# V products by column halves, and six gather slots instead of four, in a six-stage transformer kernel on one core

## The chip, the cores and the metric

The kernel runs on one core of one Trainium2 chip. The metric is the device time of one execution in microseconds (us), from the first to the last instruction of the core with what lies around them. Three timed runs of the kernel before gave a median of 2261.88 us (2260.9 to 2269.76). The profiled execution, from which every row below comes, took 2273.79 us with a span of 2272.1 us.

The engines are named as in the profile: PE is the matrix engine (PEld its weight loads), DVE the vector engine, ACT the scalar engine, POOL the general-purpose engine, SP the one that here only issues transfers.

## The reference

Input x has 4 sequences of 1024 tokens with 128 features. Six stages follow, each with a layer norm ahead and a residual sum behind:

```
x = x + 0.5 * L0_ffn(layernorm(x))      # FP6 block quantisation of x and the weight, one 128x128 product
x = x + L0_attn(layernorm(x))           # a second layer norm, QKV, 16 heads of width 8, softmax, projection
x = x + 0.5 * L0_ffn(layernorm(x))
x = x + 0.5 * L1_ffn(layernorm(x))      # experts, see below
x = x + L1_attn(layernorm(x))           # as L0_attn, with no norm of its own
x = x + 0.5 * L1_ffn(layernorm(x))

# L1_attn, per head:  softmax(q k^T / sqrt(8)) v       over all 1024 keys
# L1_ffn:  probs = softmax(x @ gate_w.T) over 8 experts
#          g, m = top_k(probs of one expert over the tokens of its sequence, k = 2 * 1024 / 8 = 256)
#          h    = gelu(x[m] @ w1[e]) @ w2[e]          # 128 -> 512 -> 128
#          out[m] += g * h                             # scatter-add, tokens may be picked by several experts
```

All of it is in float32 in the reference.

## The kernel before

Each engine runs its own program; they meet only at semaphores. The stages run in the order ffn 0, attention 0, ffn 1, experts 0 ("moe"), attention 1, experts 1.

**Attention (stages 2 and 5).** Two heads make a pair; 4 sequences times 16 heads are 32 pairs per stage. Queries and keys are split into bf16 parts, so that one head has 48 rows; the two heads of a pair lie at partitions 0 and 64. A pair is worked through in 16 units (`UNITS_A`), unit `u` being one head and one tile of 128 queries or keys.

In each unit PE does two different things for two different places. `maximum_scores` (L713, two products of 512 columns into two of the banks 0 to 3) makes the scores of 128 queries by 1024 keys for a unit that is 8 units ahead, and DVE reduces them to the row maximum in one instruction of 1024 columns (L1098). `key_scores` (L719, two products of 512 columns into a ring of three banks) makes the transposed scores of the present unit, with the maximum subtracted by three added rows; ACT takes their exponential (L601, one instruction per 512 columns) into float32 tiles. A score product may overwrite banks only when DVE has reduced the unit two before (`a_free`) and, in the ring of three, when ACT has finished the product three before (`c_free`).

The product with V, `with_v` (L723 to L732), takes the exponentials of a key tile of both heads. Its four products (two heads times two halves of the queries) have 16 output rows each and lie side by side in four column groups of the array, accumulating over 8 key tiles into one bank (7). It runs once every second unit, `LAG` = 2 key tiles behind the scores; so the last two key tiles of a pair are done in units 0 and 2 of the next one. After that ACT copies bank 7 out (L576, in unit 3), and PE waits for it (`u_evac`) in unit 4. Once a pair, in unit 11 (`TURN`), PE turns the maxima of the next pair (L737), which POOL has split into parts (L345 to L351).

PE, ACT and DVE have the first four pairs and the last four written out and the middle 24 in a loop of four pairs per pass.

**Experts (stages 4 and 6).** After the routing (DVE and PE, up to L1244, which writes the token indices), 32 units `v` (4 sequences times 8 experts, 256 tokens each) go through five steps:

- POOL `gather(v)` (L301): two indirect transfers of 128 rows from DRAM into slot `v % 4` of `xg`.
- PE `turn_rows(v)` (L894) waits for these (`rows_in`) and transposes; DVE copies to SBUF (L1252).
- PE `hidden(v)` (L905), ACT gelu (L630), PE `back(v)` (L916). PE's order per step `w` is `turn_rows(w + 2)`, `hidden(w + 1)`, `back(w)`.
- DVE `weighted(w)` (L1261) multiplies by the probability, which was gathered with the row, into slot `w % 4` of `yg`. It waits until the sum of unit `w - 4` has landed (`added`).
- POOL `add(v)` (L306): two indirect transfers that add the rows to DRAM. It waits for `y_ready(v)`, and for the sum of the same sequence two units before.

POOL issues four gathers first and then, per unit, the two transfers of `add(v)` and the two of `gather(v + 4)`. SP brings the weights of an expert for two units at a time, into two slots (L463, L464), once `back` has finished with the slot.

Of the kernel before, what the change touches and what calls it, by code (L numbers as in the profile page):

```python
# [12 lines left out]
def build(nc, x_in, attn0_w, attn0_wo, ffn_w, attn1_w, attn1_wo, bias_cols, gate_w, w1, w2, bias_rows, out, upto=6):  # L13
# [3 lines left out]
    P = 128  # L17
    B, N, D = x_in.shape
# [18 lines left out]
    LAG = 2  # L37
# [7 lines left out]
    with ctx:  # L45
# [50 lines left out]
        def bank(k, n=1):  # L96
            return PS[:, 512 * k:512 * (k + n)]
# [45 lines left out]
        xg = R5[:, o:o + 4 * CT * ROW].rearrange("p (r c d) -> p r c d", r=4, c=CT)  # L143
        o += 4 * CT * ROW
# [29 lines left out]
        U = sems("unit", "x_full", "x_ready", "h_full", "h_ready", "y_full", "y_ready", w_in=2, rows_in=4, added=B, x_back=B)  # L174
# [57 lines left out]
        def _(pool):  # L232
# [31 lines left out]
            for kind, n in STAGES:  # L264
# [26 lines left out]
                if kind == "moe":  # L291
# [7 lines left out]
                    def gather(v):  # L299
                        for c in range(CT):  # L300
                            nc.gpsimd.indirect_dma_start(out=xg[:, v % 4, c, :], out_offset=None, in_=hd[:, :],  # L301
                                                         in_offset=column(v, c)).then_inc(U["rows_in"][v % 4], 16)
# [10 lines left out]
                    for v in range(4):  # L313
                        gather(v)
                    pool.wait_ge(G["x_out"], 16 * (n + 1))
                    for v in range(UNITS):
                        b, e = unit(v)
                        pool.wait_ge(U["y_ready"], n * UNITS + v + 1)
                        if e:
                            pool.wait_ge(U["added"][b], 16 * CT * (n * E + e))  # L320
                        add(v)
                        if v + 4 < UNITS:
                            gather(v + 4)
# [319 lines left out]
        def _(pe):  # L643
# [38 lines left out]
            def attention(a, k):  # L682
# [40 lines left out]
                def with_v(s, kt):  # L723

                    for j in range(4):
                        i, h = j // 2, j % 2
                        last = nc.tensor.matmul(  # L727
                            bank(AV_BANK)[32 * j:32 * j + 16, :],
                            VL[:, s, (kt * 2 + i) * 16:(kt * 2 + i) * 16 + 16],
                            exps_of(kt, i)[:, h * HALF:(h + 1) * HALF],  # L730
                            start=kt == 0, stop=kt == TB - 1, tile_position=(0, 32 * j))
                    last.then_inc(S["av_done"], 1)  # L732
# [7 lines left out]
                def step(it, s, first=False, pairs_ahead=2, has_t=True):  # L740
# [4 lines left out]
                    for u in range(UNITS_A):  # L745
# [19 lines left out]
                        if u % 2 == 0:  # L765
                            if kt >= LAG:
                                if kt == LAG and not (first and s == 0):
                                    pe.wait_ge(S["u_evac"], p)
                                pe.wait_ge(S["c_free"], place(p, fill_of(2 * (kt - LAG) + 1, 1, has_t)) + 1)
                                with_v(s, kt - LAG)  # L770
                            elif not (first and s == 0):
                                pe.wait_ge(S["c_free"], place(p - 1, fill_of(2 * (kt + TB - LAG) + 1, 1)) + 1)
                                with_v((s + 3) % 4, kt + TB - LAG)
# [36 lines left out]
            def moe(n, k):  # L810
# [78 lines left out]
                def turn_rows(v):  # L889
                    pe.wait_ge(U["rows_in"][v % 4], 16 * CT * ((n * UNITS + v) // 4 + 1))  # L890
                    if v >= 2:
                        pe.wait_ge(U["x_ready"], n * UNITS + v - 1)
                    for c in range(CT):
                        last = nc.tensor.transpose(bank(2 + v % 2)[:, c * P:(c + 1) * P], xg[:, v % 4, c, 0:D], idf[:])  # L894
                    last.then_inc(U["x_full"], 1)
# [43 lines left out]
        def _(dve):  # L939
# [200 lines left out]
            def moe(n, k):  # L1140
# [113 lines left out]
                def weighted(v):  # L1254
# [5 lines left out]
                    for c in range(CT):  # L1260
                        ins = nc.vector.tensor_scalar(yg[:, v % 4, c, :], bank(v % 2)[:, c * D:(c + 1) * D],  # L1261
                                                      xg[:, v % 4, c, D + e:D + e + 1], 0.5, ALU.mult, ALU.mult)
# [59 lines left out]
```

## Time and profile before

| | before |
|---|---|
| median of three runs | 2261.88 us |
| the profiled execution, its span | 2273.79 us, 2272.1 us |
| granted PE clock, mean over the span | 0.875 |
| busy, share of the span | PE 80%, DVE 75%, ACT 56%, POOL 20% |
| L1098 in attention 0, first start to last | 131.4 to 762.5 us, 512 instructions |
| L1098 in attention 1, first start to last | 1258.6 to 1881.5 us, 512 instructions |
| experts 0, first gather to end of the last sum's issue | 967.21 to 1210.04 us |
| experts 1, first gather to end of the last sum's issue | 2023.58 to 2266.60 us |

The shares of the span are means over stages with different limits, so each stage is to be read by itself. The busy time of PE is that of pipelined instructions whose ends are modelled: several overlap, and the start of the next one says more than the length of one. "Idle before" is the time that an engine stood still ahead of an instruction, with what ended it; "issue" there means that the profile shows nothing that it waited for. A granted clock of 1.00 is PE's full 2.4 GHz, 0.50 is 1.2 GHz.

### The profile page before, as it was taken

What the parts mean: (1) busy time and instruction counts of PE and PEld (TensorE: products, weight loads), DVE (VectorE), ACT (ScalarE), POOL (GpSimd) and SP (SyncE); (2) the same over time, 40 slices, a digit from 0 to 9 for tenths busy, and PEclk for the clock granted to TensorE, in tenths of its full rate; (3) what the DMA queues carried; (4) which work ended last, traced back from release to release, by engine and by line L of the source; (5) the groups of instructions that cost most, each with busy time, mean ns of one, the idle gap of its engine ahead of it and who ended that gap; (6) DMA issues with size and microseconds to landing.
All of it is one profiled execution on the core that took longest, in us unless ns stands there. A gap on an engine that the chain in (4) does not pass through costs nothing.

```text
span 2272.1 us, 37757 instructions
## 1 busy us (share of the span) xinstructions
PE 1817.8 (80%) x11985; PEld 703.1 (31%) x11985; DVE 1710.4 (75%) x2339; ACT 1282.9 (56%) x2442; POOL 457.6 (20%) x567
## 2 busy tenths in 40 slices
PE   3679999999999857356666799999999999436665
PEld 1411222222222134255654112222222213335555
DVE  8899999999999996811117999999999998751111
ACT  2438888888888822011114388888888886101111
POOL 5110000000000020066763000000000000016766
PEclk9769999999999955578878699999999999567788
DMA  1025101111111103034343151111111111303433
GB/s 48 24 70 199 38 31 33 34 36 36 35 34 45 45 21 92 4 63 74 65 92 88 49 188 37 36 35 35 35 34 34 31 60 45 95 21 65 74 73 51
DMA packets 127016, 125.22 MB, mean 55 GB/s; under 512 B 21811, under 2 KB 87987, under 8 KB 126902
## 3 DMA queue, kind: packets, MB, share of 16 engines
q1 hardware_dynamic: 104374, 106.55, 15.1%
q0 software_dynamic: 22528, 17.32, 5.7%
q8 instruction: 51, 0.84, 0.2%
q14 instruction: 63, 0.52, 0.1%
HBM read 64.06 MB, written 50.59 MB: 50 GB/s over the span
## 4 chain that ended last, share of the span: by engine, by line
PE 41%; DVE 24%; issue 16%; POOL 12%; ACT 4%; DMA 2%; DVEq 0%; ACTq 0%; POOLq 0%
PE ps L727 14%; PE ps L713 13%; DVE mx L1098 13%; PE ps L719 5%; POOL out_dram L306 4%; POOL row_sums L306 4%; POOL r L301 4%; ACT r L601 3%; DVE hn L989 2%; PE ps L837 1%; PE ps L905 1%; PE ps L678 1%; PE ps L676 1%; DMA r<-token_rows,r 1%; PE ps L805 1%
## 5 line engine op out<-in xcount | busy, mean ns | idle before, releaser
L1098 DVE TENSOR_REDUCE mx<-ps 128x1 f32<-128x1024 f32 x1024 | 1206.8, 1220 | 52.2 <-PE ps L713 41.9
L601 ACT ACTIVATE r<-ps 128x512 f32<-128x512 f32 x2048 | 1058.6, 603 | 146.5 <-PE ps L719 143.6
L719 PE MATMUL ps<-ql,kl 51*128 51x512 bf16 x2048 | 676.5, 386 | 23.0 <-ACT r L601 17.8
L713 PE MATMUL ps<-kl,ql 48*128 48x512 bf16 x2048 | 624.9, 395 | 46.9 <-DVE ps L1093 13.2
L727 PE MATMUL ps<-r 128*16 128x512 f32 x4096 | 540.9, 600 | 0.0
L630 ACT ACTIVATE r<-ps 128x1024 f32<-128x1024 f32 x64 | 65.6, 1024 | 533.1 <-PE ps L905 533.1
L713 PEld LDWEIGHTS ps<-kl,ql 48*128 48x128 bf16 x2048 | 142.1, 94 | 675.6 <-DVE mx L1098 637.4
L345 POOL CAST mp<-mx 128x16 bf16<-128x16 f32 x64 | 13.6, 212 | 1194.5 <-DVE mx L1098 1194.5
L1261 DVE TENSOR_SCALAR r<-ps,r 128x128 f32<-128x128 f32 x128 | 39.0, 346 | 240.9 <-PE ps L916 240.9
L719 PEld LDWEIGHTS ps<-ql,kl 51*128 51x128 bf16 x2048 | 151.7, 93 | 210.8 <-ACT r L601 207.0
L301 POOL DMA_INDIRECT r<-token_rows,r x128 | 127.1, 993 | 280.7 <-DVE r L1244 242.2
L905 PE MATMUL ps<-r 128*128 128x256 f32 x512 | 168.1, 488 | 0.0
L894 PE MATMUL ps<-idf,r 128*128 128x128 f32 x128 | 35.1, 366 | 164.1 <-DMA r<-token_rows,r 164.1
L1252 DVE COPY r<-ps 128x256 f32<-128x256 f32 x64 | 27.1, 423 | 169.9 <-PE ps L894 169.8
L916 PEld LDWEIGHTS ps<-r 128*128 128x128 f32 x1024 | 135.6, 206 | 5.6
L653 PE MATMUL ps<-idf,hn 128*128 128x128 f32 x193 | 42.1, 366 | 115.4 <-POOL hn L289 61.8
L916 PE MATMUL ps<-r 128*128 128x128 f32 x1024 | 133.1, 287 | 0.0
L905 PEld LDWEIGHTS ps<-r 128*128 128x128 f32 x512 | 124.7, 256 | 21.2
L306 POOL DMA_INDIRECT out_dram<-r x64 | 102.1, 1596 | 58.2 <-DVE r L1261 35.5
L306 POOL DMA_INDIRECT row_sums<-r x64 | 102.2, 1597 | 57.8 <-DVE r L1261 43.2
L727 PEld LDWEIGHTS ps<-r 128*16 128x16 f32 x4096 | 67.0, 94 | 119.1 <-issue 114.5
L837 PE MATMUL ps<-r,ones 128*128 128x32 bf16 x736 | 32.8, 190 | 58.6 <-DVE r L1187 54.5
(138 smaller groups left out, 1133.1 us busy)
## 6 DMA issues: line engine op xcount, KB each, us to landing
r<-in_w_dram SPq DMA_DIRECT2D x64, 256.0 KB, 3.2
ql<-q_parts SPq DMA_DIRECT2D x128, 96.0 KB
kl<-k_parts SPq DMA_DIRECT2D x128, 96.0 KB
r<-r SPq DMA_DIRECT2D x64, 128.0 KB
contexts<-r SPq DMA_DIRECT2D x256, 32.0 KB
r<-contexts SPq DMA_DIRECT2D x32, 256.0 KB, 3.3
q_parts<-r SPq DMA_DIRECT2D x8, 768.0 KB, 3.5
k_parts<-r SPq DMA_DIRECT2D x8, 768.0 KB, 5.6
```

Of the source, the lines that this page charges most:

```text
L301: nc.gpsimd.indirect_dma_start(out=xg[:, v % 4, c, :], out_offset=None, in_=hd[:, :], in_offset=column(v, c)).then_inc(U["rows_in"][v % 4] ...
L306: nc.gpsimd.indirect_dma_start(out=total, out_offset=column(v, c), in_=yg[:, v % 4, c, :], in_offset=None, compute_op=ALU.add).then_inc(U[ ...
L601: nc.scalar.activation(exps_of(kt, i)[:, h * HALF:(h + 1) * HALF], ring_bank(c), ACT.Exp).then_inc(S["c_free"], 1)
L630: nc.scalar.activation(hid[:, v % 2, :, :].rearrange("p f c -> p (f c)"), bank(4 + 2 * (v % 2), 2), ACT.Gelu).then_inc(U["h_ready"], 1)
L713: return nc.tensor.matmul(bank(2 * (u % 2) + h), QL[rows_of, slot, qt * P:(qt + 1) * P], KL[rows_of, slot, h * HALF:(h + 1) * HALF], start ...
L719: nc.tensor.matmul(ring_bank(c), KL[rows_of, slot, kt * P:(kt + 1) * P], QL[rows_of, slot, h * HALF:(h + 1) * HALF], start=True, stop=True ...
L727: last = nc.tensor.matmul(bank(AV_BANK)[32 * j:32 * j + 16, :], VL[:, s, (kt * 2 + i) * 16:(kt * 2 + i) * 16 + 16], exps_of(kt, i)[:, h * ...
L837: last = nc.tensor.matmul(dst.rearrange("p (b e) -> p b e", b=B), ones[:], by_tile(flags, j), start=j == 0, stop=j == TB - 1)
L905: last = nc.tensor.matmul(bank(4 + 2 * r, 2)[:, f * CAP:(f + 1) * CAP], w1b[:, w % 2, f * P:(f + 1) * P], xgT[:, r, :], start=True, stop=True)
L916: last = nc.tensor.matmul(bank(r)[:, c * D:(c + 1) * D], hid[:, r, f, c * P:(c + 1) * P], w2b[:, w % 2, f, :], start=f == 0, stop=f == FT - 1)
L989: last = nc.vector.tensor_scalar(Hn[:, t, :], src[:, t, :], MEAN[:, t:t + 1], SCALE[:, t:t + 1], ALU.subtract, ALU.mult)
L1098: nc.vector.tensor_reduce(mx[:, par, i * TB + qt:i * TB + qt + 1], bank(2 * (u % 2), 2), AX, ALU.max, negate=True).then_inc(S["a_free"], 1)
```

## The change

Attention: `with_v` takes a list of parts. A part is one half of the columns (256 of 512) of each of the four products. In units 4 to 15 of a pair, an even unit issues part 0 of the key tile two behind and the odd unit after it part 1. The two key tiles left over from the pair before are issued as part 0 in unit 0, part 1 in unit 1, and both parts in unit 2; unit 3 has none. `av_done` is counted after part 1. Each product of 512 columns is so two of 256, with a weight load each.

Experts: `xg` has six slots (`GATHERS`), counted on over both stages; POOL issues six gathers first and then `gather(v + 6)` behind `add(v)`.

```diff
-        xg = R5[:, o:o + 4 * CT * ROW].rearrange("p (r c d) -> p r c d", r=4, c=CT)
-        o += 4 * CT * ROW
+        GATHERS = 6
+        xg = R5[:, o:o + GATHERS * CT * ROW].rearrange("p (r c d) -> p r c d", r=GATHERS, c=CT)
+        o += GATHERS * CT * ROW
...
-        U = sems("unit", ..., w_in=2, rows_in=4, added=B, x_back=B)
+        U = sems("unit", ..., w_in=2, rows_in=6, added=B, x_back=B)
...
                     def gather(v):
                         for c in range(CT):
-                            nc.gpsimd.indirect_dma_start(out=xg[:, v % 4, c, :], out_offset=None, in_=hd[:, :],
-                                                         in_offset=column(v, c)).then_inc(U["rows_in"][v % 4], 16)
+                            nc.gpsimd.indirect_dma_start(out=xg[:, (n * UNITS + v) % GATHERS, c, :], out_offset=None, in_=hd[:, :],
+                                                         in_offset=column(v, c)).then_inc(U["rows_in"][(n * UNITS + v) % GATHERS], 16)
...
-                    for v in range(4):
+                    for v in range(GATHERS):
                         gather(v)
                     pool.wait_ge(G["x_out"], 16 * (n + 1))
                     for v in range(UNITS):
...
                         add(v)
-                        if v + 4 < UNITS:
-                            gather(v + 4)
+                        if v + GATHERS < UNITS:
+                            gather(v + GATHERS)
...
-                def with_v(s, kt):
-
-                    for j in range(4):
-                        i, h = j // 2, j % 2
-                        last = nc.tensor.matmul(
-                            bank(AV_BANK)[32 * j:32 * j + 16, :],
-                            VL[:, s, (kt * 2 + i) * 16:(kt * 2 + i) * 16 + 16],
-                            exps_of(kt, i)[:, h * HALF:(h + 1) * HALF],
-                            start=kt == 0, stop=kt == TB - 1, tile_position=(0, 32 * j))
-                    last.then_inc(S["av_done"], 1)
+                def with_v(s, kt, parts=(0, 1)):
+
+                    for part in parts:
+                        at = slice(part * HALF // 2, (part + 1) * HALF // 2)
+                        for j in range(4):
+                            i, h = j // 2, j % 2
+                            last = nc.tensor.matmul(
+                                bank(AV_BANK)[32 * j:32 * j + 16, at],
+                                VL[:, s, (kt * 2 + i) * 16:(kt * 2 + i) * 16 + 16],
+                                exps_of(kt, i)[:, h * HALF:(h + 1) * HALF][:, at],
+                                start=kt == 0 and part == 0, stop=kt == TB - 1 and part == 1,
+                                tile_position=(0, 32 * j), skip_group_check=True)
+                    if 1 in parts:
+                        last.then_inc(S["av_done"], 1)
...
-                        if u % 2 == 0:
-                            if kt >= LAG:
-                                if kt == LAG and not (first and s == 0):
-                                    pe.wait_ge(S["u_evac"], p)
+                        if kt >= LAG:
+                            if u == 2 * LAG and not (first and s == 0):
+                                pe.wait_ge(S["u_evac"], p)
+                            if u % 2 == 0:
                                 pe.wait_ge(S["c_free"], place(p, fill_of(2 * (kt - LAG) + 1, 1, has_t)) + 1)
-                                with_v(s, kt - LAG)
-                            elif not (first and s == 0):
+                            with_v(s, kt - LAG, (u % 2,))
+                        elif not (first and s == 0) and u < 2 * LAG - 1:
+                            if u % 2 == 0:
                                 pe.wait_ge(S["c_free"], place(p - 1, fill_of(2 * (kt + TB - LAG) + 1, 1)) + 1)
-                                with_v((s + 3) % 4, kt + TB - LAG)
+                            with_v((s + 3) % 4, kt + TB - LAG, (0, 1) if u == 2 * LAG - 2 else (u % 2,))
...
                 def turn_rows(v):
-                    pe.wait_ge(U["rows_in"][v % 4], 16 * CT * ((n * UNITS + v) // 4 + 1))
+                    g, r = divmod(n * UNITS + v, GATHERS)
+                    pe.wait_ge(U["rows_in"][r], 16 * CT * (g + 1))
```

The places where PE and DVE read `xg` take the new slot number in the same way.

## Rows read from the trace of the kernel before

**Rows 1.** The page's costliest groups: busy, mean ns | idle before, releaser.
```profile
L1098 DVE TENSOR_REDUCE mx<-ps 128x1 f32<-128x1024 f32 x1024 | 1206.8, 1220 | 52.2 <-PE ps L713 41.9
L727 PE MATMUL ps<-r 128*16 128x512 f32 x4096 | 540.9, 600 | 0.0
```
**Rows 2.** Windows: PE, PEld, DVE, ACT, POOL busy, PE clock, DMA share, GB/s.
```profile
1450.00:1600.00 150.00, 146.40 (x996) 32.79 (x996) 144.86 (x124) 132.74 (x262) 6.66 (x32) 1.00 0.10 32
1050.00:1100.00 50.00, 34.44 (x182) 30.20 (x182) 6.54 (x19) 7.17 (x7) 35.24 (x28) 0.83 0.40 69
```
**Rows 3.** Timeline of DVE, attention 1: start, us, instruction, idle before.
```profile
1411.38 7.12 DVE L1098 TENSOR_REDUCE mx<-ps 128x1 f32<-128x1024 f32 x6 [0.22 <-PE ps L713]
1418.69 11.89 DVE L1098 TENSOR_REDUCE mx<-ps 128x1 f32<-128x1024 f32 x10 [0.19 <-PE ps L713]
1430.89 7.12 DVE L1098 TENSOR_REDUCE mx<-ps 128x1 f32<-128x1024 f32 x6 [0.31 <-PE ps L713]
```
**Rows 4.** Timeline of PE and PEld, attention 1, two units.
```profile
1420.43 0.09 PEld L713 LDWEIGHTS ps<-kl,ql 48*128 48x128 bf16 x1 [0.85 <-DVE mx L1098]
1420.66 0.38 PE L713 MATMUL ps<-kl,ql 48*128 48x512 bf16 x1
1421.10 0.09 PEld L713 LDWEIGHTS ps<-kl,ql 48*128 48x128 bf16 x1 [0.56 <-DVE mx L1098]
1421.52 0.39 PE L719 MATMUL ps<-ql,kl 51*128 51x512 bf16 x1
1421.84 1.05 PE L727 MATMUL ps<-r 128*16 128x512 f32 x8
1422.82 0.39 PE L713 MATMUL ps<-kl,ql 48*128 48x512 bf16 x1
```
**Rows 5.** Timeline, attention 1: ACT's copy of bank 7, and PE's turn.
```profile
1427.81 0.60 ACT L576 ACTIVATE r<-ps 128x512 f32<-128x512 f32 x1
1437.40 0.23 PE L737 MATMUL ps<-idb,mp 128*128 128x128 bf16 x1
```
**Rows 6.** The chain in order of time, attention 0, where a pass of the loop begins.
```profile
315.88 1.91 issue
```
**Rows 7.** Timeline of DVE, attention 0, the same place.
```profile
319.57 1.23 DVE L1098 TENSOR_REDUCE mx<-ps 128x1 f32<-128x1024 f32 x1 [0.95 <-PE ps L713]
```
**Rows 8.** Timeline of POOL, experts 0: first gather, last of the first eight, units 0, 1.
```profile
967.21 1.17 POOL L301 DMA_INDIRECT r<-token_rows,r  x1 [102.94 <-DVE r L1244]
976.22 0.95 POOL L301 DMA_INDIRECT r<-token_rows,r  x1 [0.30 <-issue]
983.26 1.63 POOL L306 DMA_INDIRECT row_sums<-r  x1 [6.09 <-DVE r L1261]
...
987.08 1.02 POOL L301 DMA_INDIRECT r<-token_rows,r  x1 [0.30 <-issue]
...
989.69 1.62 POOL L306 DMA_INDIRECT row_sums<-r  x1 [0.30 <-DMA row_sums<-r]
```
**Rows 9.** Timeline of POOL: last sum of experts 0; first and last of experts 1.
```profile
1208.48 1.56 POOL L306 DMA_INDIRECT row_sums<-r  x1 [0.30 <-issue]
...
2041.50 1.62 POOL L306 DMA_INDIRECT out_dram<-r  x1 [8.10 <-issue]
...
2265.05 1.55 POOL L306 DMA_INDIRECT out_dram<-r  x1 [0.30 <-issue]
```
**Rows 10.** Waits in 1010 to 1215 us: us in total, times, longest.
```profile
PE ps L894 <- DMA r<-token_rows,r: 64.5, 20, 7.9
```
**Rows 11.** The page's transfer issues: count, median us to landing.
```profile
r<-token_rows,r POOLq DMA_INDIRECT x128, 2.6
```
**Rows 12.** Timeline of PE, experts 0: a unit at full clock, then hidden at half.
```profile
981.87 1.89 PE L905 MATMUL ps<-r 128*128 128x256 f32 x8
983.60 1.95 PE L916 MATMUL ps<-r 128*128 128x128 f32 x16
```
**Rows 13.** The chain in order of time, experts 0, half clock.
```profile
1109.73 3.41 PE ps L905 x8
```

More of the change, by code:

```diff
@@ L173, in build @@
               for n in range(upto > 3 and 1 + (upto > 5))]
-        U = sems("unit", "x_full", "x_ready", "h_full", "h_ready", "y_full", "y_ready", w_in=2, rows_in=4, added=B, x_back=B)
+        U = sems("unit", "x_full", "x_ready", "h_full", "h_ready", "y_full", "y_ready", w_in=2, rows_in=6, added=B, x_back=B)
         UNITS = B * E
@@ L893, in turn_rows @@
                     for c in range(CT):
-                        last = nc.tensor.transpose(bank(2 + v % 2)[:, c * P:(c + 1) * P], xg[:, v % 4, c, 0:D], idf[:])
+                        last = nc.tensor.transpose(bank(2 + v % 2)[:, c * P:(c + 1) * P], xg[:, r, c, 0:D], idf[:])
                     last.then_inc(U["x_full"], 1)
@@ L1261, in weighted @@
                         ins = nc.vector.tensor_scalar(yg[:, v % 4, c, :], bank(v % 2)[:, c * D:(c + 1) * D],
-                                                      xg[:, v % 4, c, D + e:D + e + 1], 0.5, ALU.mult, ALU.mult)
+                                                      xg[:, (n * UNITS + v) % GATHERS, c, D + e:D + e + 1], 0.5, ALU.mult, ALU.mult)
                     ins.then_inc(U["y_ready"], 1)
```

## The prediction

> **What bounds the kernel now.** I read the costliest groups first, then one stage of each kind: busy times by windows, the timeline of the engine that stands closest to full, and who waits for whom there.
>
> In attention the windows show DVE busy 144.86 of 150 us at full PE clock, PE 146.40 by a count that overlaps itself, ACT 132.74 [rows 2]. The timeline of DVE settles it: it reduces without a gap except twice in a pair of 16 units. Ten reductions take 11.89 us and six take 7.12, so one starts 1.19 us after the other, and the two gaps are 0.19 and 0.22 to 0.31 us [rows 3]. A pair is thus 16 x 1.19 = 19.0 us of DVE and 0.5 us of waiting for PE's scores; over the whole kernel these waits are 41.9 us for 1024 reductions [rows 1]. So attention is bound by DVE to 97%, and PE can give back at most those gaps.
>
> Where the gaps come from is seen on PE. The reader should follow two units: weights and scores from 1420.43, a wait for DVE until 1421.10, the last key scores at 1421.52, the block of V products at 1421.84, and the next scores at 1422.82 [rows 4]. The block holds PE for 0.98 us in one piece, every second unit. Right after it two units of scores stand queued. One gap comes where ACT puts its copy of bank 7 between exponentials (0.60 us), the other where PE adds the turn (0.23 us) [rows 5]: in both PE reaches a 0.98 us block late, and DVE runs dry behind it.
>
> In attention 0 there is more. At the start of a pass of the loop the chain shows 1.91 us of "issue" between two exponentials, though nothing is waited for [rows 6], and DVE then stands idle for 0.95 us [rows 7]. From first to last reduction attention 0 takes 631.1 us and attention 1 622.9 (the table); I put the 8 us between them down to these stalls. The change does not touch ACT's code, so I leave them in.
>
> In the experts neither PE nor DVE is full: PE 34.4 us of 50, POOL 35.2 [rows 2]. On POOL's timeline one unit is 983.26 to 989.69, or 6.43 us: 3.82 for the two sums, 2.61 for the two gathers, each with 0.30 us between the instructions [rows 8]. But from the first sum at 983.26 to the last, ending 1208.48 + 1.56 = 1210.04, it takes 226.8 us [rows 8, 9], where 28 units with gathers and 4 without (two sums at 1.56 + 0.30 each, 3.72) would be 28 x 6.43 + 4 x 3.72 = 194.9. So 32 us are waits of POOL. The waits show PE idle for 64.5 us in 20 waits until gathered rows land [rows 10]. It is a ring: `y_ready(v)`, POOL sums `v` and gathers `v + 4`, these land, PE transposes them at the head of step `v + 2`, and only then comes `back(v + 2)`. With four slots the ring closes every two units.
>
> **Experts, the change.** With six slots `turn_rows(v + 6)` heads step `v + 4`, so the ring closes every four units. Its length: the issue of sums and gathers 6.43 us, landing 2.6 [rows 11], a PE step and DVE's products. A PE step is hidden and back: 1.89 + 1.95 us less overlap, 3.7 with the transposes at full clock [rows 12]; at half clock hidden alone is 3.41 [rows 13], so a step is some 7.5. With under 1 us for DVE this makes 14 to 18 us for four units, and POOL needs 4 x 6.43 = 25.7. POOL is the bound with 8 to 12 us to spare, so its waits go. What is late next is POOL itself.
> The sum: POOL starts with 12 gathers where it had 8. The eight take 967.21 to 977.17 [rows 8]; four more, at 0.95 + 0.30, end at 982.2, before the first sum at 983.26, whose wait of 6.09 us hides them. In experts 1 the wait is 8.10 us [rows 9], room enough. If that cover were gone, it would cost 5 us a stage. Then 26 units with gathers and 6 without: 26 x 6.43 + 6 x 3.72 = 189.5 us, to 1172.8 instead of 1210.0: 37 us. In experts 1 the first sum starts at 2041.50 and the last ends at 2266.60 [rows 9], 225.1 against 189.5: 36 us. Behind the last gather POOL needs just 3.7 us a unit, about PE's step, and PE leads by two or three units; I take off 2 us a stage for it. **Gain: 70 us**, at best 74. Lower bound: PE stays at half clock. A step of 7.5 us against 6.43 would cost 26 x 1.1 = 28 us a stage, a gain of 16. I do not take it, since PE at half clock has no gap left in such a step, and the windows show the clock at 0.83 on average with PE waiting in turns [rows 2]; a few slow steps are absorbed by the lead.
> The waits: `turn_rows` waits for another slot, `add` and `weighted` as before. The sum of unit `v - 4` that DVE waits for is then over 25 us old.
>
> **Attention, the change.** The total of columns stays. Per two units PE issues 16 V instructions of 256 columns for 8 of 512, and enters and leaves the block twice. No row shows a block of 256 columns in four column groups. Elsewhere eight float32 products of 256 columns take 983.60 - 981.87 = 1.73 us from start to start, 0.216 each, and sixteen of 128 take at most 1.95, 0.12 each [rows 12]: the time goes with the columns, and twice as many instructions add nothing by themselves. The eight instructions of a block run four side by side, so they are two streams of 512 columns, 2 x 0.43 = 0.86 of the 0.98 us; 0.12 to 0.13 are fill and exit. Entry shows as 1421.52 to 1421.84, 0.32 us, against 0.23 between two score products (1420.43 to 1420.66) [rows 4]: 0.09. So a half block is 0.43 + 0.13 = 0.56, and a unit of PE is 2 x 0.22 for the scores (two heads side by side), 0.09 and 0.56: 1.09 us. DVE takes 1.19. Every unit fits, by 0.10 us; today two units take 0.88 + 0.09 + 0.98 = 1.95 of 2.38. The change spends 0.22 of 0.43 us of PE's slack and buys an even spread.
> What it does to the gaps: in unit 4, after ACT's copy, PE has 0.56 us to do and not 0.98, and unit 3 has nothing; the turn in unit 11 falls between two half blocks. DVE tolerates a PE that is late by one reduction less the scores' own 0.7 us, 0.48. Unit 2 has both halves, 0.44 + 0.09 + 0.98, late by 0.3: within 0.48. I expect both gaps to shrink to 0.1 us or nothing. There are 64 pairs with 0.5 us, 32 us; I take **a gain of 27**. The 1.91 us stalls stay.
> Ends: at best all 41.9 less 8, 34. At worst entry and exit cost twice what I take, 0.22 more a unit: 1.31 against 1.19 is 0.12 x 16 x 64 = 123 us lost. The nearest row is the block itself with its 0.13, so I stay near the first end.
>
> Sum: -70 - 27 = -97 us. On the profiled execution 2273.8 - 97 = 2177; the median of the runs is 11.9 us lower, and I expect the same difference there: 2261.9 - 97 = **2165 us**.
>
> A rule speaks against this half. The Trainium skill, TensorEngine Tiling (Array Packing), Key Properties, says that a change of the tiling mode (not just of the tile) drains TensorE. The change doubles these. The trace agrees that there is a drain, with the 0.09 and 0.13 us above; the page gives no price, and only one above 0.16 us a switch in each direction would turn the sum.
>
> **Rivals.**
> - *Only the gathers pay.* Units of PE come out at about 1.19, the gaps stay or move: attention within 8 us of before, 2262 - 70 = 2192. For it: only 0.10 us of slack, in a chain with ACT's ring of three. Against: unit 3 is free of V products and lets PE catch up once a pair.
> - *PE's code.* A loop pass has 4 x (64 score products, 64 V products, one turn), 516 products and as many weight loads; then 772 of each. If PE can't hold these, it stalls at the start of each pass, as ACT seems to in attention 0 by 1.91 us [rows 6]. Less DVE's tolerance 1.5 us; five returns in each of two stages: 15 us, 2180. The Trainium skill, Runtime: NRT & Kernel Launch, Instruction fetch mechanics, says that PE holds 2048 instructions, the others 512, and that a taken branch to a page no longer held stalls; by its figures the new pass still fits, narrowly. No row shows PE stalled at a return.
> - *PE slow in the experts.* The clock keeps falling in gaps, and half of the 28 us a stage is lost: 2165 + 28 = 2193.
> - *Slower.* The switch between row groups and column groups costs 0.3 us more per half block than the 0.22 taken for entry and exit. A unit of PE becomes 1.39, PE the bound, 0.20 x 16 x 64 = 205 us lost, 70 gained: 2262 + 135 = 2397. It turns slower than before from 0.17 us more per unit. Against: today's entry and exit are in the rows at their price.
>
> **How the numbers follow.** Forecast 0.62, only the gathers 0.17, PE's code 0.08, slow PE in the experts 0.08, slower 0.03, something else in between 0.02. Best case 2262 - 74 - 34 = 2154, with some run-to-run spread 2147; above, the range takes in the rivals at 2180 to 2193 and some more: 2147 to 2202. 0.5% is about what a measurement tells from no change. Faster 0.96, same 0.01, slower 0.03.
>
> **What would show it.** Right: POOL in the experts at 6.4 us a unit with idle of 0.30 only; PE's waits for gathered rows under a third; the last sum's end 189 to 192 us after the first one's start; DVE in attention at 19.0 to 19.2 us a pair, its gaps under 0.2; V blocks of 8 with 0.56 us to the next scores. Wrong: waits of POOL for DVE's products remain (another ring), or the next scores come 0.65 us or more after a V block starts, or a new gap of 1 us or more at returns of PE's loop.

## The result and the profile after

The changed kernel takes 2155.56 us (median of 4 runs, 2150.65 to 2165.06) against 2262.96 us before, a ratio of 0.9525 with a 95% interval of 0.9485 to 0.9566: 107 us faster. The forecast was 2165 us, in the range 2147 to 2202. The profiled execution took 2165.06 us with a span of 2163.3, so 108.8 us less span than before. Where they went:

| stage | before | after | gain | forecast |
|---|---|---|---|---|
| attention 0, first to last reduction start | 631.1 | 611.0 | 20.1 | 27 for both |
| attention 1, the same | 622.9 | 617.0 | 5.9 | |
| experts 0, first sum's start to last sum's end | 226.8 | 188.8 | 38.0 | 35 |
| experts 1, the same | 225.1 | 188.85 | 36.3 | 35 |
| all else, by difference | 566.2 | 557.65 | 8.5 | 0 |

**Experts.** POOL's timeline after, in experts 0: first gather, the last of the first twelve, and the sums and gathers of unit 0 and 1, then the last sum (start, us, instruction, idle before).

```profile
942.39 1.17 POOL L302 DMA_INDIRECT r<-token_rows,r  x1 [98.68 <-DVE r L1251]
...
956.38 0.94 POOL L302 DMA_INDIRECT r<-token_rows,r  x1 [0.30 <-issue]
958.85 1.63 POOL L307 DMA_INDIRECT row_sums<-r  x1 [1.53 <-DVE r L1268]
960.79 1.58 POOL L307 DMA_INDIRECT row_sums<-r  x1 [0.30 <-issue]
962.68 1.02 POOL L302 DMA_INDIRECT r<-token_rows,r  x1 [0.30 <-issue]
964.00 0.98 POOL L302 DMA_INDIRECT r<-token_rows,r  x1 [0.30 <-issue]
965.28 1.62 POOL L307 DMA_INDIRECT row_sums<-r  x1 [0.30 <-DMA row_sums<-r]
...
1146.10 1.55 POOL L307 DMA_INDIRECT row_sums<-r  x1 [0.30 <-issue]
```

The four added gathers ate the wait ahead of the first sum, 1.53 us where 6.09 stood [rows 8]. From there on every instruction follows its forerunner by 0.30 us: no wait for products is left. The period of a unit is still 6.43 us. PE's waits for gathered rows have become shorter in total, but not by the two thirds that I wrote. This is the waits view of 945 to 1150 us, of the kernel after:

```profile
PE ps L901 <- DMA r<-token_rows,r: 54.3, 24, 5.7
```

It was 64.5 us in 20 [rows 10]. PE still waits there, as I read it because it now runs ahead until it stands at the next gather; it no longer holds up POOL. A wait of an engine that is not the bound says nothing by itself.

**Attention.** DVE's timeline after, in attention 1, over one pass of PE's loop:

```profile
1358.34 14.84 DVE L1105 TENSOR_REDUCE mx<-ps 128x1 f32<-128x1024 f32 x13 [0.21 <-PE ps L714]
1376.82 1.22 DVE L1105 TENSOR_REDUCE mx<-ps 128x1 f32<-128x1024 f32 x1 [3.64 <-PE ps L714]
1378.88 1.23 DVE L1105 TENSOR_REDUCE mx<-ps 128x1 f32<-128x1024 f32 x1 [0.84 <-PE ps L714]
1380.83 1.23 DVE L1105 TENSOR_REDUCE mx<-ps 128x1 f32<-128x1024 f32 x1 [0.73 <-PE ps L714]
1382.41 69.73 DVE L1105 TENSOR_REDUCE mx<-ps 128x1 f32<-128x1024 f32 x61 [0.35 <-PE ps L714]
```

Two things were not expected. Sixty-one reductions run without a gap in 69.73 us, 1.143 us each, where I had taken 1.19 for the least that DVE can do [rows 3]. And once in four pairs it stands for 3.64 us, then twice for some 0.8. There are five such places in each attention.

Single reductions show the first. The timelines of DVE, kernel before and then after:

```profile
1419.84 1.22 DVE L1098 TENSOR_REDUCE mx<-ps 128x1 f32<-128x1024 f32 x1
1421.08 1.22 DVE L1098 TENSOR_REDUCE mx<-ps 128x1 f32<-128x1024 f32 x1
1422.22 1.21 DVE L1098 TENSOR_REDUCE mx<-ps 128x1 f32<-128x1024 f32 x1
1423.46 1.23 DVE L1098 TENSOR_REDUCE mx<-ps 128x1 f32<-128x1024 f32 x1
```

```profile
1420.18 1.21 DVE L1105 TENSOR_REDUCE mx<-ps 128x1 f32<-128x1024 f32 x1
1421.32 1.22 DVE L1105 TENSOR_REDUCE mx<-ps 128x1 f32<-128x1024 f32 x1
1422.45 1.21 DVE L1105 TENSOR_REDUCE mx<-ps 128x1 f32<-128x1024 f32 x1
1423.58 1.21 DVE L1105 TENSOR_REDUCE mx<-ps 128x1 f32<-128x1024 f32 x1
```

Before, starts were 1.24 and 1.14 us apart in turn; after, 1.13 to 1.14. One record lasts 1.22 us, longer than the least spacing of 1.13, so two that follow at full pace overlap in the view, and a reduction that starts up to 0.09 us late (or a little more) shows no idle at all. The merged row of ten in 11.89 us hid five such delays.

That the longer distance is a wait for PE shows on PE. This is the second score product of the reduction at 1423.46, kernel before:

```profile
1423.05 0.38 PE L713 MATMUL ps<-kl,ql 48*128 48x512 bf16 x1
```

DVE starts 0.41 us behind it. In each attention of the kernel before, 241 of the 512 reductions start 0.41 us behind their second score product, none starts sooner, and each of the 241 follows its forerunner by 1.24 us or more. The one before, at 1422.22, had its product at 1421.33, 0.89 us earlier: there DVE was the late one.

The second thing, the standing once in four pairs, comes from PE. Its timeline after, at the same place, and the windows around it (PE, PEld, DVE, ACT, POOL busy, PE clock, DMA share, GB/s):

```profile
1371.74 0.63 PE L730 MATMUL ps<-r 128*16 128x256 f32 x8
1375.75 0.60 PE L714 MATMUL ps<-kl,ql 48*128 48x512 bf16 x1 [3.39 <-issue]
1376.82 1.05 PE L730 MATMUL ps<-r 128*16 128x256 f32 x8
```

```profile
1375.00:1381.00 6.00, 5.25 (x32) 0.94 (x36) 2.62 (x3) 2.68 (x6) 0.00 (x0) 0.51 0.15 49
1400.00:1406.00 6.00, 5.85 (x60) 1.45 (x56) 5.92 (x6) 5.84 (x12) 0.00 (x0) 1.00 0.24 75
```

PE stands for 3.39 us for "issue", nothing that it waits for. Then the granted clock is 0.51, the lower of its two levels, and a block of eight V products takes 1.05 us where 0.63 is usual. The stall costs so a second time. Such a stretch at the lower clock follows nine of the ten returns of the two attentions. The page's table of transfer queues gives a hint of the stall's nature. Its row of the kernel after (packets, MB, share of 16 engines) has three times the packets of the kernel with the gathers alone, shown below:

```profile
q8 instruction: 153, 2.51, 0.5%
```

The transfers view of a stretch says when they come. Over the four passes between PE's first and last return in attention 1, the kernel before (1443 to 1755 us) has one queue alone, that of the data; the kernel after (1372 to 1689 us) has this row beside it, nine packets of 16 KB a pass:

```profile
q1 hardware_dynamic: 7776, 10.69, 11.0%
```

```profile
q8 instruction: 36, 0.59, 0.9%
```

q8 is the queue of PE's instructions: its count moves with PE's code alone (51 in the kernel before, 91 there with PE's loop written out). So the loop that returns without a stall is not fetched again, and the one that stalls is fetched anew in every pass. Two of the packets lie at each return: at the one shown they start at 1370.96 and 1372.48 us and take 1.33 and 1.59 us, and PE stands from 1372.4 to 1375.7.

### The profile page after: what moved, and what is told of

It reads as the page before. It is cut to its first block, busy times and chain, and to the rows that moved or that the text cites. A ratio compares the mean times of both kernels' runs of the same rounds, so it can differ in the third digit from the quotient of the medians.

```text
span 2163.3 us, 45949 instructions
## 1 busy us (share of the span) xinstructions
PE 1758.4 (81%) x16081; PEld 718.9 (33%) x16081; DVE 1674.4 (77%) x2339; ACT 1299.6 (60%) x2442; POOL 456.7 (21%) x567
## 4 chain that ended last, share of the span: by engine, by line
PE 47%; DVE 27%; POOL 12%; issue 9%; ACT 2%; DMA 2%; DVEq 0%; ACTq 0%; SPq 0%; POOLq 0%
PE ps L730 20%; PE ps L714 17%; DVE mx L1105 15%; POOL out_dram L307 4%; POOL row_sums L307 4%; POOL r L302 3%; PE ps L720 3%; DVE hn L996 2%; PE ps L843 2%; ACT r L602 1%; PE ps L679 1%; PE ps L677 1%; DVE bn L963 1%; PE ps L912 1%; DVE r L1242 1%
## 5 line engine op out<-in xcount | busy, mean ns | idle before, releaser
L1105 DVE TENSOR_REDUCE mx<-ps 128x1 f32<-128x1024 f32 x1024 | 1171.7, 1214 | 61.3 <-PE ps L714 58.0
L602 ACT ACTIVATE r<-ps 128x512 f32<-128x512 f32 x2048 | 1085.2, 597 | 103.4 <-PE ps L720 81.1
L714 PE MATMUL ps<-kl,ql 48*128 48x512 bf16 x2048 | 647.8, 400 | 58.1 <-issue 33.3
L720 PE MATMUL ps<-ql,kl 51*128 51x512 bf16 x2048 | 649.2, 390 | 9.7 <-ACT r L602 6.0
L730 PE MATMUL ps<-r 128*16 128x256 f32 x8192 | 639.2, 390 | 0.0
L631 ACT ACTIVATE r<-ps 128x1024 f32<-128x1024 f32 x64 | 65.6, 1024 | 451.2 <-PE ps L912 451.2
L714 PEld LDWEIGHTS ps<-kl,ql 48*128 48x128 bf16 x2048 | 118.7, 95 | 505.1 <-DVE mx L1105 395.8
L730 PEld LDWEIGHTS ps<-r 128*16 128x16 f32 x8192 | 142.2, 95 | 385.5 <-issue 196.9
L720 PEld LDWEIGHTS ps<-ql,kl 51*128 51x128 bf16 x2048 | 142.1, 93 | 74.2 <-ACT r L602 71.5
L912 PE MATMUL ps<-r 128*128 128x256 f32 x512 | 146.5, 438 | 0.0
L923 PEld LDWEIGHTS ps<-r 128*128 128x128 f32 x1024 | 135.1, 206 | 4.9
L912 PEld LDWEIGHTS ps<-r 128*128 128x128 f32 x512 | 108.5, 223 | 15.4
L307 POOL DMA_INDIRECT row_sums<-r x64 | 102.0, 1594 | 20.7 <-issue 18.3
```

Source lines behind the costliest of these rows:

```text
L307: nc.gpsimd.indirect_dma_start(out=total, out_offset=column(v, c), in_=yg[:, v % 4, c, :], in_offset=None, compute_op=ALU.add).then_inc(U[ ...
L602: nc.scalar.activation(exps_of(kt, i)[:, h * HALF:(h + 1) * HALF], ring_bank(c), ACT.Exp).then_inc(S["c_free"], 1)
L631: nc.scalar.activation(hid[:, v % 2, :, :].rearrange("p f c -> p (f c)"), bank(4 + 2 * (v % 2), 2), ACT.Gelu).then_inc(U["h_ready"], 1)
L714: return nc.tensor.matmul(bank(2 * (u % 2) + h), QL[rows_of, slot, qt * P:(qt + 1) * P], KL[rows_of, slot, h * HALF:(h + 1) * HALF], start ...
L720: nc.tensor.matmul(ring_bank(c), KL[rows_of, slot, kt * P:(kt + 1) * P], QL[rows_of, slot, h * HALF:(h + 1) * HALF], start=True, stop=True ...
L730: last = nc.tensor.matmul(bank(AV_BANK)[32 * j:32 * j + 16, at], VL[:, s, (kt * 2 + i) * 16:(kt * 2 + i) * 16 + 16], exps_of(kt, i)[:, h * ...
```

## Experiments

Three chips were used for the runs below. The gathers alone, the halves alone, PE's loop written out and both halves together ran on one, where the kernel before took 2265.05 us; the kernel before with PE's loop written out, less V work, both loops written out and five slots on another, 2265.56 us; the last two on a third, 2259.0 us. The ratios are against these. There were 4 or 5 timed executions each, 10 for the loop written out before the change, and one for less V work and for the last two. The edits are cut to the lines that matter; `...` marks a cut.

**The gathers alone** (V products as before).

```diff
-                def with_v(s, kt, parts=(0, 1)):
+                def with_v(s, kt):
...
-                            with_v(s, kt - LAG, (u % 2,))
+                                with_v(s, kt - LAG)
...
```

> The six gather slots alone, V products as before. Theory: the experts' stages gain by themselves what they gained in the changed kernel, 38 + 36 = 74 us by the ends of the last sums there, and attention stays as it was: 2263 - 74 = 2189 us. Rival: the gain in the experts needs attention to end earlier or the clock to be in another state; then less than 60 us. Reductions of attention: 1.142 and 1.243 us apart in turn, as before.

Measured: 2191.53 us (2187.67 to 2194.8), ratio 0.9669 [0.9627, 0.9711], 73.5 us faster. The sums of the experts take 188.7 us in both stages, from first start to last end; the reductions of attention 632.4 and 622.8 us. As expected. Its row of instruction transfers:

```profile
q8 instruction: 51, 0.84, 0.2%
```

**The halves alone** (four gather slots). This is the kernel before with the attention part of the change:

```diff
-                def with_v(s, kt):
+                def with_v(s, kt, parts=(0, 1)):
...
-                                with_v(s, kt - LAG)
+                            with_v(s, kt - LAG, (u % 2,))
...
```

> The column halves alone, four gather slots. Theory: in the changed kernel the reductions of attention lost 34 + 35 us of small delays (each under 0.5 us over a spacing of 1.131), and paid 16 + 31 us in ten stalls of PE at the returns of its loop. So the halves alone bring 20 to 30 us: 2233 to 2243 us, with some eight to ten gaps of 4 to 6 us between reductions. Rival: the total is additive but the gaps are due to something else in the changed kernel (transfers, the clock), and are absent here: then 2190 to 2200.

Measured: 2227.08 us (2218.82 to 2232.45), ratio 0.9833 [0.979, 0.9876], 38 us faster, more than the 20 to 30 expected. The reductions take 606.1 and 612.4 us, 25.0 and 10.5 less than before. Ten gaps are there, of 2.5 to 3.5 us (3.7 to 4.7 from start to start, against the 4 to 6 expected), and 153 packets of instructions; they belong to the halves, not to the gathers. With 4 runs each the two parts add up to 73.5 + 38 = 111.5 against 107 together.

**The loop of PE written out, in the changed kernel.**

```diff
-                with pe.Fori(1, PAIRS // 4 - 1) as it:
+                for it in range(1, PAIRS // 4 - 1):
```

> The changed kernel with PE's loop over the middle 24 pairs written out, the other engines still looping. Theory: the gaps of 4 to 6 us between reductions come from PE's return to the head of a loop pass that the change made 1.5 times as long; without returns they go, but for the 0.5 to 1.9 us that ACT's own return costs in attention 0. The gaps total 22 us less their normal spacing in attention 0 (5 x about 3.0) and 25 us less that in attention 1 (5 x about 3.9), with the slow restart behind each some 45 us in all: 2156 - 40 = 2110 to 2120 us. Rival: PE waits at these places for transfers that come once per four pairs; then writing the loop out changes nothing, 2156. Second rival: straight code of that length can't be fetched fast enough either and stalls elsewhere: above 2150.

Measured: 2112.28 us (2110.62 to 2115.9), ratio 0.9323 [0.9284, 0.9363], 43 us below the changed kernel. DVE's timeline in attention 1, its whole middle:

```profile
1209.41 124.38 DVE L1105 TENSOR_REDUCE mx<-ps 128x1 f32<-128x1024 f32 x109 [0.73 <-PE ps L714]
1333.98 426.17 DVE L1105 TENSOR_REDUCE mx<-ps 128x1 f32<-128x1024 f32 x373 [0.18 <-PE ps L714]
```

373 reductions without a gap, 586.4 us from first to last. Both rivals fall: no transfer of data is waited for at these places, and straight code of this length keeps up. It is fetched too, but ahead of need: the transfers view from 1348 to 1641 us, over four passes' worth, has

```profile
q8 instruction: 24, 0.39, 0.5%
```

and PE stands nowhere for it. The whole kernel has 123 such packets. So it is not packets as such that cost, but those that a return has to wait for. In attention 0 a shorter gap stayed, five times:

```profile
379.14 1.22 DVE L1105 TENSOR_REDUCE mx<-ps 128x1 f32<-128x1024 f32 x1 [1.28 <-PE ps L714]
380.66 72.06 DVE L1105 TENSOR_REDUCE mx<-ps 128x1 f32<-128x1024 f32 x63 [0.30 <-PE ps L714]
```

**The same in the kernel before.** The same edit, nothing else.

> The kernel before with PE's loop written out and nothing else. Theory: its loop pass is short enough for PE to return without a stall (no gap of 3 us or more at its returns in attention 1), so writing it out brings nothing: 2263 us within 5. Rival: PE's returns cost a little each time also before, hidden in the 1.24 us spacings; then 10 us or more faster.

Measured: 2264.25 us, ratio 0.9989 [0.9973, 1.0006], attention 632.8 and 622.8 us. No change within 0.3%, so PE's returns cost nothing that shows before the change; they became dear by it.

**Both halves one behind the other, in the even unit.** Twice the V instructions as in the changed kernel, with neither the second switch nor the spread.

```diff
-                            with_v(s, kt - LAG, (u % 2,))
+                                with_v(s, kt - LAG)
...
```

The new call issues both parts and stands where `u % 2 == 0` alone.

> The changed kernel, but both column halves issued one behind the other in the even unit, as the whole block was before: twice the V instructions, no second switch, no even spread. Theory: the gain of attention is from the spread, the loss from the length of the code. So the reductions alternate again (1.14 and 1.24 us, or a little more), the returns of PE's loop cost 3 to 5 us each, and the kernel takes 2189 + 30 to 45 = 2220 to 2235 us, slower than the gathers alone. Rival: narrower products help by themselves (finer grains between waits): then about 2156.

Measured: 2233.83 us (2232.57 to 2242.05), ratio 0.9866 [0.9821, 0.9911]: 42 us slower than the gathers alone, from which it differs only by narrower products. The reductions take 646.5 and 648.8 us. PE's timeline in attention 1 shows a block at full clock:

```profile
1505.04 1.06 PE L730 MATMUL ps<-r 128*16 128x256 f32 x16
```

Sixteen products of 256 columns take 1.06 us, eight of 512 took 1.05 [rows 4]. So their number costs nothing while they run; the loss is at the returns: the 16 reductions around each of the ten returns take 37 us more than with the gathers alone, all the others 3 us more. DVE's timeline around one:

```profile
1490.11 6.00 DVE L1104 TENSOR_REDUCE mx<-ps 128x1 f32<-128x1024 f32 x5 [0.20 <-PE ps L714]
1498.80 1.22 DVE L1104 TENSOR_REDUCE mx<-ps 128x1 f32<-128x1024 f32 x1 [2.69 <-PE ps L714]
1501.32 2.36 DVE L1104 TENSOR_REDUCE mx<-ps 128x1 f32<-128x1024 f32 x2 [1.29 <-PE ps L714]
```

And the pace between returns is the old one, five in 6.00 us, 1.2 each. The rival, that finer grains help by themselves, falls: it is the spread that helps.

**Less V work in the kernel before.**

```diff
-                            bank(AV_BANK)[32 * j:32 * j + 16, :],
+                            bank(AV_BANK)[32 * j:32 * j + 16, 0:HALF if kt == 0 else HALF // 2],
...
-                            exps_of(kt, i)[:, h * HALF:(h + 1) * HALF],
+                            exps_of(kt, i)[:, h * HALF:h * HALF + (HALF if kt == 0 else HALF // 2)],
```

> The kernel before with half of the V work left out: after the first key tile of a pair only the first 256 of 512 columns are multiplied, in one block every second unit, with no second switch and no more instructions. It asks what DVE's own pace is. Theory: in the kernel before every second reduction waited 0.10 us for scores, unseen since its record still overlapped; with PE early, all are 1.13 to 1.14 us apart, as in the changed kernel: 512 reductions of a stage from first to last in 585 to 600 us instead of 622.9 to 631.1, the kernel near 2263 - 60 = 2203. Rival: DVE's pace is 1.19 us on average whatever PE does, and the changed kernel's 1.13 comes from where its scores are written at which time: then 620 us.

Measured, one run: 2224.84 us; attention 605.2 and 588.4 us, against the 585 to 600 expected. Attention 0, where ACT's returns still stall, lies above it, and the kernel's 2203 was missed by 22 us. DVE's timeline in attention 1:

```profile
1402.51 18.19 DVE L1098 TENSOR_REDUCE mx<-ps 128x1 f32<-128x1024 f32 x16 [0.17 <-PE ps L713]
1420.87 18.20 DVE L1098 TENSOR_REDUCE mx<-ps 128x1 f32<-128x1024 f32 x16 [0.17 <-PE ps L713]
```

Sixteen reductions in 18.19 us are 1.137 each, in the old arrangement of the work. Of the 512 in a stage, 27 and 31 start 0.41 us behind their score product, where it was 241. DVE's own pace is 1.13 to 1.14 us whichever kernel it is; at 1.19 it was waiting for PE. Attention got shorter by 25.9 + 34.5 = 60 us, but the span by only 49 (2272.1 to 2223.1) and the time, against the median before, by 41. 11 us came back outside the reductions, 8 of them between attention 1 and the first gather behind it (142.1 to 150.2 us), where the granted clock was 0.58 against 0.67. Why the clock was lower there is open.

**The loops of PE and ACT written out, in the changed kernel.** PE's as above, and

```diff
-                with act.Fori(1, PAIRS // 4 - 1) as it:
+                for it in range(1, PAIRS // 4 - 1):
```

> The changed kernel with the loops of PE and of ACT written out. Theory: the gaps of 1.3 + 0.3 us left in attention 0 when only PE's loop is written out come from ACT's returns; five of them go, 8 us: 2112 - 8 = 2104 us, and no gap above 1 us is left in the middle of either attention. Rival: they come from DVE's return or from SP's transfers, and stay: 2112.

Measured: 2098.08 us (2093.35 to 2102.23), ratio 0.9266 [0.924, 0.9291]. The gaps in attention 0 went with ACT's loop:

```profile
179.21 529.18 DVE L1105 TENSOR_REDUCE mx<-ps 128x1 f32<-128x1024 f32 x466
```

466 reductions without one gap; the two stages take 583.0 and 583.8 us, so attention 0 is no longer the longer one, in line with what the prediction put down to ACT's stalls. It brought 14 us rather than 8. Attention 0 alone gave 12.7: where ACT stands for 1.8 to 2.1 us at a return, DVE's rows show only the part that its unit of lead did not cover, and the pace of the 63 behind it, 1.144 us, was also slower than 1.136 now. This is the fastest of all kernels here, 57 us below the changed one.

**Five gather slots, in the changed kernel.**

```diff
-        GATHERS = 6
+        GATHERS = 5
...
```

> The changed kernel with five gather slots in place of six: the ring of gather, landing, PE's step, DVE and sum closes every three units. Theory: the ring is 14 to 18 us long and POOL needs 3 x 6.43 = 19.3 us for three units, so POOL is still the bound; from the first sum's start to the last one's end 189 to 192 us, the kernel within 3 us of 2156. Rival: the ring is longer than that, as PE is at half clock in part; then some waits of POOL for products come back, 195 to 205 us a stage, 2165 to 2185 us.

Measured: 2166.9 us (2164.65 to 2176.25), ratio 0.9578 [0.9544, 0.9612]. From first sum's start to last sum's end 191.7 us in both stages, as expected, with no wait of POOL for products behind the first: POOL is still the bound, and the ring of three units is shorter than 19.3 us. But 191.7 is 2.9 more than with six slots in each stage. One unit's gathers (2.6 us) that six slots put ahead of the first sum, into a wait, now stand between the sums; that wait is 3.86 us here. I had this in the expectation's 189 to 192 and forgot it in the kernel's 3 us. Of the 11 us between the medians the trace explains 6; the profiled executions differ by 2.7 (2165.06 and 2167.78), and the medians come from four runs each, not side by side.

**How long may PE's pass be?** Both halves together in the even unit, but only some key tiles in halves. Every second:

```diff
+                    narrow = kt % 2 == 0
-                    for part in parts:
-                        at = slice(part * HALF // 2, (part + 1) * HALF // 2)
+                    for part in parts if narrow else (0,):
+                        at = slice(part * HALF // 2, (part + 1) * HALF // 2) if narrow else slice(0, HALF)
...
```

> How long may PE's loop pass be? As the kernel with both halves issued together in the even unit, but only every second key tile is in two column halves, the others in one piece: 4 x 160 products and as many weight loads in a pass, some 1290 instructions beside the waits (1032 before the change, 1544 after). Theory: PE holds a certain length of code, and the stall at a return comes in one step once the pass is longer than that; by the Trainium skill's figure (Runtime: NRT & Kernel Launch, Instruction fetch mechanics: 2048 instructions in blocks of 256) none of the passes should stall, so the limit lies lower, or the loop needs a block or two to spare. Here either no gap over 3 us in attention 1 (limit above this length), or five of 3 to 5 us as with the long pass. Rival: the stall grows with the number of instructions: gaps of about 2 us.

Three of four (`narrow = kt % 4`, that is all but the key tiles 0 and 4):

> As the kernel with every second key tile in halves, but three of four key tiles: some 1416 products and loads in a pass. Theory of one step: five gaps of 3 to 5 us in attention 1, or none, and whichever it is, its size is that of the full length or nothing. Rival, growth with length: about 3 us, between the others.

Measured, one run each, 2193.55 us for every second tile and 2221.37 us for three of four (2259.0 us before):

| kernel | products and loads in a pass of PE | attention 0 | attention 1 | packets of instructions | of these in each pass of PE's loop, attention 0 and 1 | PE standing over 1.5 us for "issue" at returns |
|---|---|---|---|---|---|---|
| gathers alone | 1032 | 632.4 | 622.8 | 51 | 0 and 0 | none |
| every second tile | 1288 | 632.9 | 623.5 | 57 | 0 and 0 | none |
| three of four | 1416 | 660.4 | 623.0 | 105 | 9 and 0 | attention 0: twice at each of the five; attention 1: none |
| all | 1544 | 646.5 | 648.8 | 153 | 9 and 9 | once at each of the five, in both |

The kernel with three of four is the telling one. Its pass is equally long in both stages, and stalls in one of them only. DVE's timeline of its attention 0, a return:

```profile
401.44 1.23 DVE L1105 TENSOR_REDUCE mx<-ps 128x1 f32<-128x1024 f32 x1 [2.33 <-PE ps L714]
406.49 2.36 DVE L1105 TENSOR_REDUCE mx<-ps 128x1 f32<-128x1024 f32 x2 [3.82 <-PE ps L714]
```

Its two gaps are two stalls of PE. PE's timeline of the same place:

```profile
400.81 0.38 PE L714 MATMUL ps<-kl,ql 48*128 48x512 bf16 x1 [2.95 <-issue]
403.58 1.91 PE L731 MATMUL ps<-r 128*16 128x256 f32 x16 [2.03 <-issue]
```

At the head of the pass PE stands for 2.9 to 3.3 us, at the full length for 2.9 to 3.5: so the stall comes in one step, as the theory had it, and does not grow with the length. But a second one of 1.9 to 2.6 us follows within a unit, so this stage loses 28 us against the gathers alone, where the longer pass lost 14; "nothing, or the size of the full length" holds for the single stall and not for the loss. And it all hangs on where the pass lies, as code brought in blocks would have it: 48 packets of instructions more for one stage that stalls, 96 to 102 for two. This also fits ACT, which stalls in attention 0 and not in 1 with the same code in each. Another queue of instructions, q14, has 5 packets in each of these passes of attention 0 and none in attention 1, in the kernel before as in those of this table; writing out ACT's loop took its count from 63 to 50, which writing out PE's did not.

The Trainium skill, Runtime: NRT & Kernel Launch, Instruction fetch mechanics, says this in general: code comes in blocks of 256 instructions, and a taken branch to one outside the window that is held has to fetch it. The trace agrees as to the fetching. The same section of the Trainium skill gives PE room for 2048 instructions, and the window as two such blocks. Neither is the length that a loop could have here: the pass of 1288 products and loads was not fetched again, and that of 1416, 1626 instructions with the waits beside them, was too long in one of two places. What decides between the two places was not looked for.

## Why the prediction was right

- **Experts: right by its steps.** POOL was the bound at 6.43 us a unit, the ring closed late, the prologue hid in the first wait. I took off 2 us a stage for the end behind the last gather; the rows show 188.8 and not 191.5, so nothing was lost there. 74 us measured against 70.
- **Attention: the sum right, two of its terms wrong.** 26 us were measured against 27, but as 35 + 37 - 15 - 31: the gain of the spread, as the kernel with PE's loop written out has it against the one before (631.1 to 595.7 and 622.9 to 586.4, 35.4 and 36.5), less what the returns take (611.0 - 595.7 = 15.3 and 617.0 - 586.4 = 30.6). That the sum came out is luck: a gain forecast 45 us too small, and a loss of 46 us that the sum did not have.
- The step that failed first was "one starts 1.19 us after the other", taken as DVE's floor. It was a mean of 1.14 and 1.24, where nearly every second start waited for PE behind a whole block. DVE was bound to 93% in attention (18.2 of 19.5 us a pair), not 97%. The gain was not the 0.5 us of visible gaps in a pair but 1.1 us. "At best 34" was therefore too low a bound.
- PE's code was a rival with 0.08, and it is what happened, in both stages. Its mechanism was right, its price was not: 1.5 us a return were forecast, 3 to 6 measured (46 us for ten), since I counted neither the half-clock time behind the stall nor a stall of over 3 us on PE. Its reason against, that the new pass still fits, was worth less than the row of ACT's 1.91 us that spoke for it. Of the signs of being wrong that I had named, a new gap of 1 us or more at returns of PE's loop, this one came, with the time right all the same.
- PE's price of a half block was right, 0.56 us and 1.09 for a unit. PE's timeline after, in attention 1:

```profile
1401.77 0.63 PE L730 MATMUL ps<-r 128*16 128x256 f32 x8
1402.33 0.39 PE L714 MATMUL ps<-kl,ql 48*128 48x512 bf16 x1
...
1403.42 0.39 PE L714 MATMUL ps<-kl,ql 48*128 48x512 bf16 x1
```

  From the V block to the next scores 0.56 us, from scores to scores 1.09. But the slack was 0.04 us against DVE's true 1.13, not 0.10 against 1.19. A switch that cost 0.05 us more would have made PE the bound.
- Of the signs of being right, PE's waits under a third did not come (54.3 us against 64.5), and a pair takes DVE some 18.3 us (16 x 1.143), less than the 19.0 to 19.2 named. POOL's 6.43 us, its idle of 0.30 and the 0.56 us came; the experts' 188.8 us lie just under 189 to 192.
- The slower rival fell, as did "only the gathers pay": the halves alone are 38 us faster.
- 8.5 us of the gain lie in other stages, mostly between the end of attention and the first gather (204.7 to 200.1 and 142.1 to 138.8 us). The change has nothing there. In the kernel with the gathers alone these are 195.8 and 140.8 us, so they move from kernel to kernel; their cause was not sought.

## What to carry to other kernels

A record of an instruction can be longer than the distance at which the engine can start the next. Idle time is then hidden up to that difference, so take an engine's pace from the smallest distance of two starts, not from a merged row's mean; a pattern of two distances in turn is a wait. Spreading another engine's long block evenly over the units of the bound engine is worth what this pattern and the gaps in sight add up to. More instructions in a loop's body may cost nothing while they run and several us each time the loop returns: look for "issue" on that engine there and for instruction packets that keep coming in the middle of the loop, where a loop that is held has none (their total says little: written-out code has many and did not stall), and write the loop out if there is room, which here turned a gain of 107 us into one of 167.

## What the runs showed of the hardware

- A return of PE to the head of a pass with 1544 products and loads costs 3.4 us of standstill (the one shown; 2.8 to 4.4 in the ten of the changed kernel), and behind nine of the ten a stretch at the lower clock (0.51 granted in the 6 us shown). With 1032 or 1288 PE does not stand, with 1416 it does in one of two places, there twice at each return.
- A loop that returns without standing has no instruction packet in its passes; PE's pass that stalls has nine, ACT's five.
- Straight code has no such cost: PE ran 6 passes of that length written out at DVE's pace, with 24 packets in the time of four passes.
- Narrower float32 products in four column groups: 16 of 256 columns take 1.06 us, 8 of 512 take 1.05.
- A maximum over 128 x 1024 float32 in the accumulation banks takes DVE 1.13 us from start to start at best, though a record says 1.22. When it waits, it starts 0.41 us behind the start of the last score product of 512 columns.
